# Sandwich block on one core: the scores in another order, masks first in a sum, and another head and tail

## The chip, the cores and the metric

One core of a Trainium2 chip. The metric is the device time of the whole program in microseconds; less is better. The profile comes from one execution.

## What is computed

The input x has four batches of 1024 tokens with 128 features. Each batch goes through two blocks, each with a layer norm ahead and behind (cut from the reference):

```
x = x + layernorm(attention(layernorm(x)))
x = x + layernorm(ffn(layernorm(x)))
attention: xn = layer_norm(x)*g + b; 16 heads of 64;
           scores = q k^T / 8, masked to keys k >= query; softmax; h @ w0 + b0 + residual
ffn:       gates from the first token of each batch (top 2 of 8 experts, softmax);
           x + sum over experts of gate * (x down^T) up
```

The mask is unusual: a query sees its own and the later keys.

## The kernel before

The 16 heads are worked in pairs, so with four batches there are 32 pairs (N), and the main loop has a **slot** t for each, with two slots ahead and one behind. The engines' programs are written out by hand and meet in semaphores; every engine works strictly in the order of its own program. A slot has three **stretches** g = 0, 1, 2.

For a pair, the scores are computed twice on TensorE:

- **First scores** (`score`, L506 to L520, here S0 to S8): with queries on partitions, from the high parts of q and k, into the bank pair `s_ps`. VectorE reduces each to a row's maximum (`maxima`, L883 to L896). The maxima, turned by TensorE ("m", `turn_shift`), go by DMA into `shift_row`. There is one `s_ps`: L510 makes TensorE wait for the maximum of the S before.
- **Second scores** (`score_t`, L522 to L548, here T0 to T9): with keys on partitions, three products of high and low parts (L540), the shift by a product with `pick` (L543), and the mask at the diagonal (L547). They go to two bank pairs `st[0]` and `st[1]` in turn; T of step s waits for the exponential of step s - 2. ScalarE takes the exponential (L751).
- **Weighing** (`weigh`, L550 to L565): the exponentials times v, into `po`. POOL adds the exponentials up (L408) for the denominators; TensorE sums them over partitions (`sum_up`, L567), and four small DMAs, a reciprocal on VectorE (L1033) and a way through DRAM (`spread_sums`) bring the inverse to all partitions. POOL multiplies (`normalise`, L415) and TensorE projects (L584).

S runs one or two slots ahead of T. The order of TensorE in a stretch is a string, S for a first score and T for a second; the numbers are dealt out from `S_STEPS` and `T_STEPS`:

```
S_STEPS = [(1, range(3, 6)), (1, range(6, 9)), (2, range(0, 3))]
T_STEPS = [range(0, 3), range(3, 7), range(7, 10)]
ORDER = ["STTSTS", "STTSTTS", "STTSTS"]
```

After the string come the **fills** of the stretch (`fills`, L64 to L92: the projections of q, k and v of a later pair, the turn m, the sum, the out projection, and the work of the blocks around), and then the weighings of the stretch's T.

Ahead of the loop, POOL makes all constants and masks (L333 to L369), and VectorE, ScalarE and TensorE wait for `s_const`; ScalarE and TensorE also wait for all eight small loads, that of bv last. Then come two layer norms in halves, the transposes, and the first q. Behind the loop (L843 on) the last batch goes through its last normalisations whole, 1024 columns at a time.

## Time and profile before

| what | us |
|---|---|
| median of 3 runs | 1151.55 (1151.12 to 1152.7) |
| the profiled execution | 1153.15 |
| its span | 1151.4 |
| mean granted clock of TensorE over the span | 0.962 |
| busy: TensorE (PE) | 1040.7 (90%) |
| busy: POOL | 710.2 (62%) |
| busy: VectorE (DVE) | 580.9 (50%) |
| busy: ScalarE (ACT) | 541.6 (47%) |

The span runs from the first instruction to the last; the time of an execution also holds what lies around it, 1.75 us here. A TensorE record begins when the instruction is issued and ends when its last column has left the array, so neighbours overlap. A granted clock of 1.00 is 2.4 GHz, and 0.50 is 1.2 GHz.

### The profile page before, as it was taken

The page shows a single profiled execution, that of the slowest core. Times are in us where ns is not written, and L with a number is a line of the kernel's source. Part 1 is how long each engine was busy: PE and PEld are TensorE (multiplying, and loading weights), DVE is VectorE, ACT ScalarE, POOL GpSimd, SP SyncE. Part 2 cuts the span into 40 slices and gives each one's busy share as a digit, 9 for nine tenths or more (in the row PEclk, how much of TensorE's full clock was granted, in tenths as well). Part 3 has the DMA queues.
Part 4 walks back from the last instruction along what each step waited for, and adds up shares of the span by engine and source line. Part 5 has one row for each costly group of instructions (what it writes and reads, how often), then busy time and mean ns, then how long its engine had stood idle before and what let it go on. Part 6 is the DMA issues. An engine that isn't in the chain of part 4 may idle for free.

```text
span 1151.4 us, 22786 instructions
## 1 busy us (share of the span) xinstructions
PE 1040.7 (90%) x9160; PEld 643.2 (56%) x9160; DVE 580.9 (50%) x982; ACT 541.6 (47%) x738; POOL 710.2 (62%) x505
## 2 busy tenths in 40 slices
PE   1589999999999999999999999999999999999712
PEld 1355665666566655666655665666665666565411
DVE  3445455445446556555646556455655545553122
ACT  3124554554444564654454554564454454544313
POOL 7016667666666767676666767666676666665720
PEclk9789999999999999999999999999999999999856
DMA  3000000001001000001002000000002100000120
GB/s 99 0 20 2 20 20 20 21 21 39 20 21 31 9 21 20 21 20 39 20 21 57 21 5 18 21 20 20 21 20 57 21 17 7 20 20 20 20 55 18
DMA packets 63175, 27.63 MB, mean 24 GB/s; under 512 B 40160, under 2 KB 54880, under 8 KB 63072
## 3 DMA queue, kind: packets, MB, share of 16 engines
q1 hardware_dynamic: 63072, 26.18, 9.8%
q8 instruction: 74, 1.21, 0.5%
q14 instruction: 29, 0.24, 0.1%
HBM read 23.28 MB, written 2.36 MB: 22 GB/s over the span
## 4 chain that ended last, share of the span: by engine, by line
PE 76%; DVE 8%; ACT 8%; issue 3%; POOL 2%; DMA 1%; SPq 1%; POOLq 0%; ACTq 0%; DVEq 0%
PE po L562 20%; PE st L540 16%; PE s_ps L514 8%; PE st L584 5%; PE st L543 5%; DVE least L894 4%; PE st L485 3%; ACT ring L751 3%; ACT total L751 3%; PE pp L572 3%; PE st L486 2%; PE st L487 2%; PE s_ps L518 2%; PE st L501 2%; PE st L547 2%
## 5 line engine op out<-in xcount | busy, mean ns | idle before, releaser
L408 POOL TENSOR_TENSOR total<-total,ring 128x1024 f32<-128x1024 f32 (+3 forms) x320 | 549.2, 1716 | 343.4 <-PE po L562 290.2
L894 DVE TENSOR_REDUCE least<-s_ps 128x2 f32<-128x1024 f32 (+2 forms) x320 | 318.0, 1011 | 304.3 <-PE s_ps L518 205.0
L751 ACT ACTIVATE ring<-st 128x1024 f32<-128x1024 f32 (+1 forms) x256 | 234.9, 918 | 225.6 <-PE st L543 151.4
L562 PE MATMUL po<-ring,v_sb 128*64 128x512 f32 (+3 forms) x1280 | 210.7, 467 | 0.0
L514 PE MATMUL s_ps<-k_high,q_high 64*128 64x512 f32 (+3 forms) x768 | 164.7, 440 | 20.9 <-DVE least L894 16.2
L540 PE MATMUL st<-q_low,k_high 64*128 64x512 f32 (+3 forms) x768 | 169.3, 436 | 8.4 <-DVE k_low L941 3.1
L562 PEld LDWEIGHTS po<-ring,v_sb 128*64 128x64 f32 x1280 | 89.0, 137 | 135.4 <-issue 125.7
L540 PE MATMUL st<-q_high,k_low 64*128 64x512 f32 (+3 forms) x768 | 133.7, 343 | 0.0
L540 PE MATMUL st<-q_high,k_high 64*128 64x512 f32 (+3 forms) x768 | 133.4, 342 | 0.0
L543 PE MATMUL st<-shift_row,pick 64*128 64x512 bf16 (+3 forms) x768 | 130.0, 333 | 0.0
L514 PEld LDWEIGHTS s_ps<-k_high,q_high 64*128 64x128 f32 x768 | 74.4, 189 | 70.4 <-issue 36.5
L751 ACT ACTIVATE total<-st 128x1024 f32<-128x1024 f32 x64 | 65.6, 1026 | 66.7 <-PE st L543 34.8
L540 PEld LDWEIGHTS st<-q_low,k_high 64*128 64x128 f32 x768 | 73.9, 187 | 34.7 <-ACT total L751 19.6
L415 POOL TENSOR_TENSOR o_norm<-o_raw,inv_row 128x1024 f32<-128x1024 f32 x32 | 76.0, 2376 | 14.8 <-DMA inv_row<-sums_dram 14.8
L757 ACT COPY o_raw<-po 128x512 f32<-128x512 f32 x64 | 37.4, 584 | 91.4 <-PE po L562 91.1
L540 PEld LDWEIGHTS st<-q_high,k_high 64*128 64x128 f32 x768 | 73.0, 185 | 8.1
L584 PE MATMUL st<-w_sb,o_norm 128*128 128x128 f32 x512 | 65.8, 284 | 12.0 <-POOL o_norm L415 11.9
L540 PEld LDWEIGHTS st<-q_high,k_low 64*128 64x128 f32 x768 | 73.7, 187 | 2.5
L584 PEld LDWEIGHTS st<-w_sb,o_norm 128*128 128x128 f32 x512 | 64.8, 200 | 17.9 <-issue 13.7
L543 PEld LDWEIGHTS st<-shift_row,pick 64*128 64x128 bf16 x768 | 37.6, 93 | 65.2 <-issue 62.6
L941 DVE SCALAR_TENSOR_TENSOR q_low<-st,bias_col,q_high 128x1024 fp32r<-128x1024 f32 x32 | 41.1, 1284 | 63.0 <-ACT q_high L779 63.0
L518 PE MATMUL s_ps<-mask_half,ident_half 64*128 64x128 bf16 x1024 | 72.0, 224 | 0.0
(128 smaller groups left out, 1316.5 us busy)
## 6 DMA issues: line engine op xcount, KB each, us to landing
inv_row<-sums_dram SPq DMA_DIRECT2D x64, 256.0 KB, 4.0
x_a<-x SPq DMA_DIRECT2D x4, 512.0 KB, 4.8
sums<-sums_row SPq DMA_DIRECT2D x128, 2.0 KB, 2.1
x_b<-x SPq DMA_DIRECT2D x4, 512.0 KB, 5.6
out<-res_b SPq DMA_DIRECT2D x4, 512.0 KB, 4.1
ring<-w_pairs SPq DMA_DIRECT2D x1, 1152.0 KB, 8.4
shift_row<-shift_t SPq DMA_DIRECT2D x64, 4.0 KB
w_sb<-w SPq DMA_DIRECT2D x1, 512.0 KB, 5.1
```

The costliest lines, as they stand in the source:

```text
L408: nc.gpsimd.tensor_tensor(so_far, so_far, tile_of(n, s)[:, :, col:col + w], ALU.add).then_inc(s_add, 1)
L415: nc.gpsimd.tensor_tensor(o_norm[:], o_raw[n % 2][:], inv_row[:], ALU.mult).then_inc(s_norm, 1)
L514: last = nc.tensor.matmul(s_ps[:, h, col:col + w], q_high[n % 3][rows[h], i * P:(i + 1) * P], k_high[n % 3][rows[h], k0:k0 + w], start=Tru ...
L518: last = nc.tensor.matmul(s_ps[:, h, col:col + P], ident_half[rows[h], a, :], mask_half[rows[h], a, :], start=False, stop=(a == 1))
L540: nc.tensor.matmul(dst[h], k[rows[h], keys], q[rows[h], queries], start=(q is q_low[b]), stop=False)
L543: last = nc.tensor.matmul(dst[h], pick[rows[h], :], shift_row[n % 2][rows[h], queries], start=False, stop=not diagonal)
L562: last = nc.tensor.matmul(po[h * D:(h + 1) * D, 0:w], v_sb[(n // 2) % 2][:, j, c0:c0 + D], tile_of(n, s)[:, h, col:col + w], start=(s in F ...
L584: last = nc.tensor.matmul(at("out", n, 0)[:, t * P:(t + 1) * P], o_norm[:, t * P:(t + 1) * P], w0_sb[:, n % PAIRS, :], start=True, stop=True)
L751: nc.scalar.activation(tile_of(n, s)[:, :, 0:w], st[s % 2][:, :, 0:w], ACT.Exp, scale=SCALE).then_inc(s_exp, 1)
L757: nc.scalar.copy(o_raw[n % 2][:, half * HALF:(half + 1) * HALF], po[:]).then_inc(s_o, 1)
L894: last = nc.vector.tensor_reduce(least[:, :, a:a + 1], s_ps[:, :, col:col + w], AX.X, ALU.max, negate=True)
L941: nc.vector.scalar_tensor_tensor(out=low[n % 3][:], in0=src, scalar=bias_col[:, n % PAIRS, w:w + 1], in1=high[n % 3][:].bitcast(fp32), op0 ...
```

## The change

Five things, in the order of the program:

1. **Head.** x comes in two loads; POOL makes only what the layer norm and the transposes need ahead of it, and the halves of the masks and the router's constants later; the zeros of `shift_row` come from VectorE; no engine waits for the small loads before it uses them. The first q is projected half by half as x_low comes; the first k goes to the other bank (`x = (1, 0, 1)[g]`). Pair 0's S alternate between `s_ps` and `both`, the pair of banks that `po` and `pp` now are. In slot -1 the turn m is filled ahead of the stretch's S.
2. **Order.** ORDER begins with T, and T and S alternate.
3. **Inside a T.** The masks of all its pieces come first, then the shifts, cut at the mask's edge, and then the three products.
4. **Waits.** `need` leaves out a wait of TensorE that an earlier one already implies.
5. **Tail.** Loop slot N is gone. TensorE sums the last pair's exponentials over keys with a matrix of ones (`sum_last`), VectorE inverts and multiplies, the out projection of the last two pairs is summed in the bank, and all that follows goes by halves of 512 tokens, with two output loads of half the size. POOL, not VectorE, adds the residual of batch 2.

```diff
     S_STEPS = [(1, range(3, 6)), (1, range(6, 9)), (2, range(0, 3))]
-    ORDER = ["STTSTS", "STTSTTS", "STTSTS"]
+    ORDER = ["TSTSTS", "TSTSTST", "TSTSTS"]
     RING = 5
...
         x, y = ((1, 0), (1, 0), (0, 1))[g]
+        if t == -2:
+            x = (1, 0, 1)[g]
...
+            for half in range(2):
+                sp.dma_start(x_a[:, 4 * half:4 * half + 4, :],
+                             x[bass.ds(half * HALF, HALF), :].rearrange("(t p) e -> p t e", p=P)).then_inc(s_x[half], 16)
+            for dst, src in ((ln_col[:], ln_gb), (bias_col[:], qk_bias.rearrange("a p n -> p a n"))):
+                sp.dma_start(dst, src).then_inc(s_cols, 16)
             load_weights(0, 2)
-            for dst, src in ((ln_col[:], ln_gb), (bias_col[:], qk_bias.rearrange("a p n -> p a n"))):
-                sp.dma_start(dst, src).then_inc(s_small, 16)
...
-            nc.gpsimd.memset(ident_half[:], 0.0)
-            nc.gpsimd.memset(mask_half[:], 0.0)
-            nc.gpsimd.memset(pick[:], 0.0)
-            nc.gpsimd.memset(ones[:], 1.0)
-            nc.gpsimd.memset(earlier[:], 1.0)
-            nc.gpsimd.memset(own[:], 1.0).then_inc(s_const, 1)
...
                 if count == 1:
                     low_w(0, slice(0, 2))
+            halves_of_masks()
             low_w(1, slice(2, 8))
-            pool.wait_ge(s_small, 16 * 8)
+            gate_constants()
+            pool.wait_ge(s_small, 16 * 6)
...
                 if s == 0:
-                    pe.wait_ge(s_high, 2 * n + 2)
-                reach(pe, s_max, BLOCK_STEPS * n + s)
+                    need(s_high, 2 * n + 2)
+                if n == 0:
+                    need(s_const, 4)
+                    need(s_max, s - 1)
+                else:
+                    need(s_max, BLOCK_STEPS * n + s)
+                bank = scores_of(n, s)
                 rows = [slice(h * D, (h + 1) * D) for h in range(2)]
                 for i, k0, w, col, diagonal in BLOCKS[s]:
                     for h in range(2):
-                        last = nc.tensor.matmul(s_ps[:, h, col:col + w], q_high[n % 3][rows[h], i * P:(i + 1) * P],
+                        last = nc.tensor.matmul(bank[:, h, col:col + w], q_high[n % 3][rows[h], i * P:(i + 1) * P],
                                                 k_high[n % 3][rows[h], k0:k0 + w], start=True, stop=not diagonal)
...
+                pieces = []
                 for _, j, w, col in TILES[s]:
-                    keys, queries = slice(j * P, (j + 1) * P), slice(half * HALF, half * HALF + w)
-                    dst = [st[s % 2][:, h, col:col + w] for h in range(2)]
-                    diagonal = j // 4 == half
-                    for k, q in ((k_high[b], q_low[b]), (k_low[b], q_high[b]), (k_high[b], q_high[b])):
+                    pieces.append((slice(j * P, (j + 1) * P), slice(half * HALF, half * HALF + w), col, w, j // 4 == half))
+                masked = [piece for piece in pieces if piece[4]]
+
+                for i, (_, _, col, w, _) in enumerate(masked):
+                    for a in range(2):
                         for h in range(2):
-                            nc.tensor.matmul(dst[h], k[rows[h], keys], q[rows[h], queries], start=(q is q_low[b]),
-                                             stop=False)
+                            nc.tensor.matmul(st[s % 2][:, h, col + w - P:col + w], mask_half[rows[h], a, :],
+                                             ident_half[rows[h], a, :], start=(i == 0 and a == 0), stop=False)
+                spans = [(queries.stop - P, col + w - P, P) for _, queries, col, w, _ in masked]
+                spans += [(queries.start, col, w - P * masks) for _, queries, col, w, masks in pieces if w > P * masks]
+                for i, (q0, col, w) in enumerate(spans):
                     for h in range(2):
-                        last = nc.tensor.matmul(dst[h], pick[rows[h], :], shift_row[n % 2][rows[h], queries], start=False,
-                                                stop=not diagonal)
-                    for a in range(2 * diagonal):
+                        nc.tensor.matmul(st[s % 2][:, h, col:col + w], pick[rows[h], :],
+                                         shift_row[n % 2][rows[h], q0:q0 + w], start=(i == 0 and not masked), stop=False)
+                for i, (keys, queries, col, w, _) in enumerate(pieces):
+                    for part, (k, q) in enumerate(((k_low[b], q_high[b]), (k_high[b], q_low[b]), (k_high[b], q_high[b]))):
                         for h in range(2):
-                            last = nc.tensor.matmul(dst[h][:, w - P:w], mask_half[rows[h], a, :],
-                                                    ident_half[rows[h], a, :], start=False, stop=(a == 1))
+                            last = nc.tensor.matmul(st[s % 2][:, h, col:col + w], k[rows[h], keys], q[rows[h], queries],
+                                                    start=False, stop=(part == 2 and i + 1 == len(pieces)))
                 last.then_inc(s_st, 1)
 
             def weigh(n, s):
...
+            def sum_last(half, steps):
+
+                if half == 0:
+                    need(s_max, BLOCK_STEPS * N)
+                    need(s_add, SUMS * (N - 1) + sums_before(6))
+                for s in steps:
+                    need(s_exp, STEPS * (N - 1) + s + 1)
+                    for k, (_, j, w, col) in enumerate(TILES[s]):
+                        for h in range(2):
+                            last = nc.tensor.matmul(s_ps[h * D:(h + 1) * D, half, 0:w], ones[:],
+                                                    tile_of(N - 1, s)[:, h, col:col + w], start=(s in FIRST),
+                                                    stop=(s in LAST and k + 1 == len(TILES[s])))
+                last.then_inc(s_last_sum, 1)
...
                 for g in range(3):
+                    if (t, g) == (-1, 2):
+                        fill(*fills(t, g)[0])
                     ahead, blocks = S_STEPS[g]
...
                         fill(use, bank)
                     if 0 <= t < N:
                         for s in T_STEPS[g]:
                             weigh(t, s)
-
+                            if (t, s) == (N - 1, 7):
+                                sum_last(0, (0, 6))
+
+            sum_last(1, (7, 8, 9))
             b = B - 1
...
-            pe.wait_ge(s_first, B)
-            nc.tensor.matmul(pp[:, 0:EXPERTS], first_tok[:], router_sb[:], start=True, stop=True).then_inc(s_tail, 1)
-            pe.wait_ge(s_ut_out, 2)
+            need(s_exp, STEPS * N - 1)
...
             for a in range(2):
-                last = nc.tensor.matmul(st[1][:, a, :], down_sb[:], u_t[:, a * 512:(a + 1) * 512], start=True, stop=True)
-            last.then_inc(s_tail, 1)
-            pe.wait_ge(s_dg, 2)
-            pe.wait_ge(s_upg, B)
+                need(s_last_o, a + 1)
+                for t in range(4 * a, 4 * a + 4):
...
+            last.then_inc(s_zero, 1)
+            dve.wait_ge(s_x[0], 16)
             norm_stats(0, x_a, low).then_inc(s_var, 1)
+            dve.wait_ge(s_x[1], 16)
...
+            mine = o_raw[(N - 1) % 2]
+            for a, src in enumerate((mine[:, 0:HALF], po[:])):
+                half = slice(a * HALF, (a + 1) * HALF)
+                dve.wait_ge(s_last_sum, a + 1)
+                link(nc.vector.reciprocal(u_t[:, half], s_ps[:, a, :]))
+                dve.wait_ge(s_o, 2 * N - 1)
+                dve.wait_ge(s_pv, STEPS * N - 3 * (1 - a))
+                nc.vector.tensor_tensor(mine[:, half], src, u_t[:, half], ALU.mult).then_inc(s_last_o, 1)
```

The place of the S in the middle, on TensorE, at the start of stretch 0 (L514 and L518 are S3, the rest T0 and T1; `both` is the new name for the banks of `po` and `pp`). Before:

```order
L514 MATMUL s_ps<-k_high,q_high 128x384 x2
L518 MATMUL s_ps<-mask_half,ident_half 128x128 x4
L514 MATMUL s_ps<-k_high,q_high 128x128 x2
L518 MATMUL s_ps<-mask_half,ident_half 128x128 x4
L540 MATMUL st<-q_low,k_high 128x512 x2
L540 MATMUL st<-q_high,k_low 128x512 x2
L540 MATMUL st<-q_high,k_high 128x512 x2
L543 MATMUL st<-shift_row,pick 128x512 x2
L540 MATMUL st<-q_low,k_high 128x512 x2
L540 MATMUL st<-q_high,k_low 128x512 x2
L540 MATMUL st<-q_high,k_high 128x512 x2
L543 MATMUL st<-shift_row,pick 128x512 x2
```

and in the changed kernel (L593 the shift, L598 the products, L559 and L563 S3):

```order
L593 MATMUL st<-shift_row,pick 128x512 x2
L598 MATMUL st<-q_high,k_low 128x512 x2
L598 MATMUL st<-q_low,k_high 128x512 x2
L598 MATMUL st<-q_high,k_high 128x512 x2
L559 MATMUL s_ps<-k_high,q_high 128x384 x2
L563 MATMUL s_ps<-mask_half,ident_half 128x128 x4
L559 MATMUL s_ps<-k_high,q_high 128x128 x2
L563 MATMUL s_ps<-mask_half,ident_half 128x128 x4
L593 MATMUL st<-shift_row,pick 128x512 x2
L598 MATMUL st<-q_high,k_low 128x512 x2
L598 MATMUL st<-q_low,k_high 128x512 x2
L598 MATMUL st<-q_high,k_high 128x512 x2
```

T0 has moved ahead of S3, and T1 follows S3, so S4, which comes next in both, has one T between it and S3 where it had two. Inside T0 the shift now stands first.

The end of TensorE's program, from the weighing of the last pair's step 7. Before:

```order
L562 MATMUL po<-total,v_sb 64x512 x2
L562 MATMUL po<-ring,v_sb 64x256 x2
L562 MATMUL po<-ring,v_sb 64x384 x2
L562 MATMUL po<-ring,v_sb 64x128 x2
L572 MATMUL pp<-total,ones 32x512 x4
L584 MATMUL st<-w_sb,o_norm 128x128 x16
```

and in the changed kernel (L639 is `sum_last`, L740 the out projection of pair 30):

```order
L613 MATMUL both<-total,v_sb 64x512 x2
L639 MATMUL s_ps<-total,ones 64x512 x2
L639 MATMUL s_ps<-ring,ones 64x384 x2
L639 MATMUL s_ps<-ring,ones 64x128 x2
L613 MATMUL both<-ring,v_sb 64x256 x2
L613 MATMUL both<-ring,v_sb 64x384 x2
L613 MATMUL both<-ring,v_sb 64x128 x2
L639 MATMUL s_ps<-total,ones 64x512 x2
L639 MATMUL s_ps<-ring,ones 64x256 x2
L639 MATMUL s_ps<-ring,ones 64x384 x2
L639 MATMUL s_ps<-ring,ones 64x128 x2
L740 MATMUL st<-w_sb,o_norm 128x128 x8
```

Seven matmul pairs with `ones` have come in among and behind the weighings, the small product L572 is gone, and the out projections of pairs 30 and 31 follow directly.

## Rows read from the trace of the kernel before

**Rows 1.** The page, part 4: the chain that ended last, share of the span by engine.
```profile
PE 76%; DVE 8%; ACT 8%; issue 3%; POOL 2%; DMA 1%; SPq 1%; POOLq 0%; ACTq 0%; DVEq 0%
```
**Rows 2.** Stretches: us; busy PE, PEld, DVE, ACT, POOL (count); clock; DMA; GB/s.
```profile
330.00:1020.00 690.00, 680.96 (x6169) 420.85 (x6167) 382.10 (x622) 355.43 (x478) 469.91 (x314) 1.00 0.10 23
1048.00:1051.40 3.40, 1.97 (x30) 1.42 (x27) 0.00 (x0) 2.15 (x4) 1.60 (x1) 1.00 0.00 0
1051.40:1054.80 3.40, 3.40 (x16) 3.28 (x16) 0.00 (x0) 0.00 (x0) 0.00 (x0) 0.50 0.01 2
1081.00:1151.40 70.40, 16.96 (x70) 12.04 (x70) 16.35 (x75) 16.83 (x41) 16.32 (x14) 0.60 0.11 30
```
**Rows 3.** Timeline of TensorE, slot's stretch 0: start, us, instruction, count [idle before].
```profile
320.76 0.45 PE L514 MATMUL s_ps<-k_high,q_high 64*128 64x384 f32 x2
...
324.02 0.40 PE L540 MATMUL st<-q_high,k_low 64*128 64x512 f32 x2
324.26 0.39 PE L540 MATMUL st<-q_high,k_high 64*128 64x512 f32 x2
...
325.05 0.50 PE L514 MATMUL s_ps<-k_high,q_high 64*128 64x512 f32 x2 [0.17 <-DVE least L894]
325.49 1.06 PE L572 MATMUL pp<-total,ones 128*32 128x512 f32 x8
```
**Rows 4.** Timeline of VectorE in the same stretch: the maxima of S3, S4, S5.
```profile
321.62 1.29 DVE L894 TENSOR_REDUCE least<-s_ps 128x2 f32<-128x768 f32 x2 [3.60 <-PE s_ps L518]
323.77 1.23 DVE L894 TENSOR_REDUCE least<-s_ps 128x2 f32<-128x1024 f32 x1 [0.86 <-PE s_ps L514]
325.60 1.23 DVE L894 TENSOR_REDUCE least<-s_ps 128x2 f32<-128x1024 f32 x1 [0.60 <-PE s_ps L514]
```
**Rows 5.** Timeline of stretch 1: S6, S7, T6, k fill; and S7's maximum.
```profile
301.38 0.38 PE L514 MATMUL s_ps<-k_high,q_high 64*128 64x256 f32 x2
...
304.01 0.48 PE L514 MATMUL s_ps<-k_high,q_high 64*128 64x512 f32 x2
...
305.32 0.45 PE L540 MATMUL st<-q_low,k_high 64*128 64x384 f32 x2
...
307.46 0.50 PE L485 MATMUL st<-x_low,wqk_high 128*128 128x512 f32 x1
...
304.66 1.23 DVE L894 TENSOR_REDUCE least<-s_ps 128x2 f32<-128x1024 f32 x1 [1.05 <-PE s_ps L518]
```
**Rows 6.** Timeline of stretch 2: S0, and the turn of the shifts.
```profile
312.21 0.50 PE L514 MATMUL s_ps<-k_high,q_high 64*128 64x512 f32 x2
...
316.68 0.23 PE L578 MATMUL pp<-ident_bf,shift 128*32 128x128 bf16 x1
```
**Rows 7.** Waits of TensorE from 110 to 1020 us: total, times, longest.
```profile
PE st L540 <- DVE k_low L941: 3.1, 8, 0.7
```
**Rows 8.** The head: the load of x (us to landing), then the timeline.
```profile
x_a<-x SPq DMA_DIRECT2D x1, 512.0 KB, 4.2
...
8.12 0.87 DVE L874 BATCH_NORM_STATS2 stats<-x_a 128x6 f32<-128x128 f32 x4 [8.12 <-POOL pick L367]
...
14.12 3.18 ACT L696 ACTIVATE y_a<-x_a,moments 128x128 f32<-128x128 f32 x8 [5.80 <-DMA bv_col<-bv]
...
35.53 0.50 PE L514 MATMUL s_ps<-k_high,q_high 64*128 64x512 f32 x2 [1.20 <-ACT k_high L779]
...
40.34 0.80 PE L514 MATMUL s_ps<-k_high,q_high 64*128 64x512 f32 x2 [1.32 <-DVE least L894]
...
72.97 0.50 PE L540 MATMUL st<-q_low,k_high 64*128 64x512 f32 x2 [0.43 <-ACT v_sb L783]
```
**Rows 9.** Timeline of the tail.
```profile
1094.11 0.25 DVE L1033 RECIPROCAL inv_sums<-sums 128x16 f32<-128x16 f32 x1
...
1102.26 2.34 POOL L415 TENSOR_TENSOR o_norm<-o_raw,inv_row 128x1024 f32<-128x1024 f32 x1 [14.82 <-DMA inv_row<-sums_dram]
...
1114.45 3.19 ACT L696 ACTIVATE res_b<-acc,moments 128x128 f32<-128x128 f32 x8 [21.21 <-POOL moments L384]
```

More of the change, by code:

```diff
@@ L97, in sandwich_kernel @@
     filled = {}
-    for t in range(-2, N + 1):
+    for t in range(-2, N):
         for g in range(3):
@@ L250, in sums_before, with scores_of @@
             return sum(len(TILES[k]) for k in SUMMED if k < s)
+        def scores_of(n, s):
+            return both if n == 0 and s % 2 else s_ps
         def half_of(s):
@@ L450, in _ @@
                     for s in T_STEPS[g]:
[L451 removed]
+                        if 0 <= t < N and s in SUMMED and (t, s) not in LAST_SUMS:
                             add(t, s)
@@ L483, in project @@
                 for c in range(2):
+                    if not b:
+                        need(s_xlow, c + 1)
                     dst, tokens = at(*use)[:, c * HALF:(c + 1) * HALF], slice(c * HALF, (c + 1) * HALF)
@@ L517, in score @@
                         for h in range(2):
-                            last = nc.tensor.matmul(s_ps[:, h, col:col + P], ident_half[rows[h], a, :],
+                            last = nc.tensor.matmul(bank[:, h, col:col + P], ident_half[rows[h], a, :],
                                                     mask_half[rows[h], a, :], start=False, stop=(a == 1))
@@ L653, in _ @@
                             score_t(t, s)
-                    for use, bank in fills(t, g):
+                    for use, bank in fills(t, g)[(t, g) == (-1, 2):]:
                         if bank != "pp" and 0 <= t < N:
-                            pe.wait_ge(s_exp, STEPS * t + T_STEPS[g][-1] + (bank == T_STEPS[g][-1] % 2))
+                            need(s_exp, STEPS * t + T_STEPS[g][-1] + (bank == T_STEPS[g][-1] % 2))
                         fill(use, bank)
@@ new lines, in _ @@
+            need(s_norm, N - 1)
+            for t in range(QB):
+                nc.tensor.matmul(at_half(st[0], t), o_norm[:, t * P:(t + 1) * P], w0_sb[:, (N - 2) % PAIRS, :],
+                                 start=(t % 4 == 0), stop=False)
+            for a in range(2):
+                need(s_last_o, a + 1)
+                for t in range(4 * a, 4 * a + 4):
+                    last = nc.tensor.matmul(at_half(st[0], t), o_raw[(N - 1) % 2][:, t * P:(t + 1) * P],
+                                            w0_sb[:, (N - 1) % PAIRS, :], start=False, stop=(t % 4 == 3))
+                last.then_inc(s_last_out, 1)
@@ new lines, in _ @@
+            need(s_exp, STEPS * N)
+            need(s_free[1], filled[N, 0][1])
+            for a in range(2):
+                need(s_last_u, a + 1)
+                turn_four(y_a, a, st[1][:, a, :]).then_inc(s_last_turn, 1)
+            for a in range(2):
+                half = slice(a * HALF, (a + 1) * HALF)
+                need(s_ut_out, a + 1)
+                nc.tensor.matmul(both[:, a, :], down_sb[:], u_t[:, half], start=True, stop=True).then_inc(s_last_down, 1)
+                if a == 0:
+                    need(s_first, B)
+                    nc.tensor.matmul(s_ps[:, 0, 0:EXPERTS], first_tok[:], router_sb[:], start=True, stop=True
+                                     ).then_inc(s_last_logit, 1)
@@ new lines, in _ @@
+            wait_taken(dve, "out", N - 3, 0)
+            for a, tiles in enumerate((low, high)):
+                dve.wait_ge(s_last_out, a + 1)
+                rows = acc[b % 2][:, 4 * a:4 * a + 4, :]
+                link(nc.vector.tensor_tensor(rows, st[0][:, a, :].rearrange("p (j e) -> p j e", e=E), rows, ALU.add))
+                norm_stats(2, acc[b % 2], tiles).then_inc(s_var, 1)
+            dve.wait_ge(s_xa, 16 * B)
+            for a, tiles in enumerate((low, high)):
+                dve.wait_ge(s_last_r, a + 1)
+                rows = slice(4 * a, 4 * a + 4)
+                link(nc.vector.tensor_tensor(x_a[:, rows, :], x_a[:, rows, :], y_a[:, rows, :], ALU.add))
+                norm_stats(3, x_a, tiles).then_inc(s_var, 1)
```

278 lines of the change are left out of this document (156 added, 122 removed).

## The prediction

> **What bounds the kernel now.** I began with the chain of work that ended last, to see which engine sets the time: 76% of it is TensorE, 8% VectorE's, 3% "issue" [rows 1]. Then the stages. From 330 to 1020 us TensorE has a record open 680.96 of 690 us, at a granted clock of 1.00; from 1081 us on only 16.96 of 70.40 us, at 0.60 [rows 2]. So there is a long middle in which every hundredth of a us in TensorE's own order counts, and a tail (and a head) in which it waits for others.
>
> Then one slot of the middle, 298.72 to 329.92 us, in TensorE's order of time. I read it by starts, since a matmul's record overlaps the next one's. A second score ("T", a step of score_t) of 512 columns is four products 0.24 us apart [rows 3], so 0.94 us. A first score ("S") writes the only score bank, and the next S may start only when VectorE has reduced it. In stretch 0 S3 starts at 320.76 and its maximum runs 321.62 to 322.91; S4's runs 323.77 to 325.00, and S5 starts at 325.05, 0.05 us after it; its maximum starts 0.55 us later [rows 3, 4]. That gives the loop from one S to the next: plain, 0.55 + 1.23 + 0.05 = **1.83 us**; with masks, where S7 takes 0.65 us from its start to its maximum [rows 5], **1.93 us**; with two pieces, 0.86 + 1.29 + 0.05 = 2.20 us behind the weighing, of which I take 0.16 off where a T stands ahead and hides S's weight load (0.10 off a plain S; both are estimates, the bounds are zero and 0.2). What TensorE does between two S is free up to that length, and what is missing is idle time. Before, two T lie between the first and second S (1.9 us) and one between the second and third; S stands first, so that its loop begins at once.
>
> **The change, part by part.** *The order in the middle.* Now each stretch begins with a T, and one T stands between any two S. A T lasts 0.94 to 1.05 us where a loop wants 1.2 to 1.5 us beside S's own stream, so TensorE waits twice in each stretch, and the first T comes on top, as nothing of the S chain runs beside it.
> - Stretch 0: before, 320.76 to 325.49 = 4.73 us [rows 3]. Now T0 0.99 (with a weight load behind the weighing), S3 to S4 2.04, S4 to S5 1.83, S5 to the next fill 0.44 [rows 3]: 5.30, **+0.57**. T1 and T2 lie inside.
> - Stretch 1: before, 301.38 to 307.46 = 6.08. Now T3 0.99; S6 to S7 2.00 (as S3, with one reduction of 1.23 less the hidden load); S7 to S8 1.93; then S8 and T6, which only change places: 305.32 to 307.46 = 2.14, less 0.06 for weight loads that hide behind T6's joined masks [rows 5]. 7.00 to 7.06, I take 7.03: **+0.95**.
> - Stretch 2: before, 312.21 to 316.68 = 4.47 [rows 6]. Now T7 with its masks 1.06, S0 to S1 1.73 (the plain loop less 0.10), S1 to S2 1.93, S2 to the turn 0.40: 5.12, **+0.65**.
>
> Stretch 1 comes 31 times with its S, stretches 0 and 2 30 times outside the head: 17.1 + 29.5 + 19.5 = 66.1 us. Nothing else waits for it: the exponentials lie beside it on ScalarE, POOL's sums have a slot of 31 us and use two thirds. Back comes the wait of eight T for k_low, 3.1 us in all [rows 7]: T6 now runs between VectorE's last maximum and the k fill, so k_low is early. **+63 us.**
>
> *Masks and shift first in each T.* The columns are the same: the shift row's product is cut in two where a mask stands, 128 and the rest, and two short streams add up to the long one. I cost it at zero, since a T now begins with the short bf16 weight load; in the two slots that have few or no S I give it -1 us.
>
> *Fewer waits on TensorE.* They were met already. Bounds: zero, and the whole of "issue", 3% of the span or 34 us [rows 1]. I take zero: T1 follows T0 in stretch 0 without a gap although it has two waits.
>
> *The head.* Before, VectorE's first statistics start at 8.12 us, released by POOL's masks, and ScalarE's first normalisation at 14.12 us, released by the slow load of bv [rows 8]. Now both wait for half of x: the whole was there 4.2 us after its issue at 0.8 us [rows 8], the half at about 4.3. Without bv y could have started at 11.1 (statistics and root took 3.0 us), so it starts at 7.3 rather than 14.12: 6.8 us. The first projection starts on half of x, 1.3 us more; k's projection goes to the other bank and need not wait for q_low, 2.7 us. So S0 starts at 24.3 and not at 35.53 [rows 8]. The nine S of pair 0 had one bank, and TensorE sat 1.32 us before S2 [rows 8] and about as long before most; on two banks VectorE's 1.3 us sets the pace between the fills, and the turn of the shifts goes ahead of three S: 7 us more, so T0 at about 54.3, not 72.97 [rows 8]. That is 18.7 us; slot 0's stretch 0 gives 1.1 back, since its S3 no longer runs in the wait for v: **-17.6 us**, -14 to -21.
>
> *The tail.* Before, the last pair's sums go through POOL, a gather, DRAM and back; POOL sat 14.82 us until they had landed, at 1102.26, and the acc addition came at 1108.5 [rows 9]. Now TensorE sums the exponentials itself, seven more pairs of matmuls (about 4.2 us at the weighing's pace), VectorE takes two reciprocals of 512 columns and multiplies, and the out projection ends at about 1090.5. A reciprocal of 128x16 took 0.25 us [rows 9]. Were all of it columns, 512 would take 8 us; at the pace of a maximum of 1024, 0.6 us. I take 0.15 us of the 0.25 as what any small operation costs, so 6 ns a column and 3.1 us. The first hides behind the second sum; the second is in the way: 18 us are left to gain. Then all goes by halves: three normalisations of 3.19 us [rows 9] and the statistics ahead of them overlap their halves, and each of the three rounds is some 3.5 to 4 us shorter: 11.5 us. **-29.5 us**, -25 to -31 with the bounds of the reciprocal.
> The Trainium skill (VectorE: DVE Perf Modes, First, the fixed hardware budget) says that a reciprocal is an iterative divide with a repeat count of 8. By that a column would take about eight times the 1.2 ns of a maximum's, 4.9 us for 512 (an estimate), and the tail would gain 27.5 us; the row of 16 columns can't tell this from my 3.1.
>
> **Sum.** 1151.4 + 63 - 1 - 17.6 - 29.5 = 1166.3 us of span. The profiled execution took 1153.15 us around its span of 1151.4, and the median of the runs is 1151.55, so span and median may be set equal: **1166 us**. A measurement of this kernel tells about 0.2%, 2.3 us, from no change.
>
> **The rivals.**
> 1. *TensorE gets its issue time back.* Half of its waits go, and each T opens with a cheap load. For it: 3% issue in the chain [rows 1] and a short gap at each switch between fills, weighing and scores. Against it: these gaps stand where nothing is waited for, and VectorE's loop hides what PE saves between two S. If half to all of it comes back, 17 to 30 us, the time is **1136 to 1149 us**. It decides from 17 us on. Chance 0.17.
> 2. *The clock falls in the middle.* The stretch from 1048.00 to 1051.40 had TensorE busy 1.97 of 3.40 us, at 1.00 (2.4 GHz), and the next 3.40 us were granted 0.50 (1.2 GHz) [rows 2]. Stretch 1 will have waits of about 0.3 and 0.7 us close together, some 70% busy by records. If it falls in a quarter to all of the slots, at 1.7 us each (3.40 us at half the clock do 1.70 us of work), this adds 14 to 53 us: **1180 to 1219**. Chance 0.10.
> The Trainium skill (TensorE: Matmul & The Clock Gate, Why this matters for your kernels) has it that throughput falls only after gaps of over about 3 us between bursts. By that rule this rival can't be, as no wait here comes near; the rows disagree, since the clock fell behind waits of under 1 us each.
> 3. *The order costs nothing.* If an S could start before its maximum is done, the middle would stay: 1151 - 48 = **1103 us**. The 0.05 us between a maximum's end and S5's start speak against it [rows 3, 4]. Chance 0.03.
> 4. *The two sides cancel*, middle at 1.5 us a slot: 1149 to 1154. Chance 0.05.
>
> **The numbers.** Forecast, slower at 1154 to 1180: chance 0.65, with 1166 the likeliest. Slower 0.65 + 0.10 + 0.01 = 0.76; the same 0.04; faster 0.20. The range leaves out rival 3, the lower half of rival 1 and the upper half of rival 2: 1143 to 1186.
>
> **What would show it.** A slot of 33.2 us instead of 31.2. VectorE's maxima as the releaser of two S in each stretch, TensorE idle for them some 50 us in all. S0 at about 24, the first T at 54, the last output's end about 30 us after the last weighing's shift. Slots of 31 us or less would make the order's step wrong; a granted clock under 1.00 between 100 and 1000 us would mean rival 2.

## The result, and the profile after

The changed kernel takes 1162.74 us in the median of 20 executions (1155.54 to 1163.63), the kernel before 1152.44 us (1150.11 to 1153.91): the ratio of the means is 1.0076, with a 95% interval of 1.0063 to 1.009. It is slower, by 0.8 to 0.9%, clear of the noise. The forecast was 1166 us. Of the times of the changed kernel six lie from 1155.54 to 1158.15 us (mean granted clock 0.984 to 0.985), twelve from 1162.67 to 1163.63 (0.975 to 0.977) and two between; the profiled execution is of the first group, 1155.84 us around a span of 1154.1.

The chain that ended last, by engine, answers to [rows 1]; VectorE's share has gone from 8% to 24%:
```profile
PE 71%; DVE 24%; issue 2%; ACT 2%; POOL 1%; DMA 0%; POOLq 0%; ACTq 0%
```
Two stretches of the changed kernel, with the columns of [rows 2]: the middle, where TensorE has a record open 44.5 us less than before at the same clock of 1.00, and the tail.
```profile
330.00:1020.00 690.00, 636.48 (x6079) 408.58 (x6081) 363.90 (x602) 337.27 (x451) 443.94 (x299) 1.00 0.10 23
1112.00:1154.10 42.10, 18.13 (x100) 12.39 (x96) 24.54 (x86) 16.28 (x39) 11.17 (x15) 0.67 0.09 25
```
TensorE's waits, whole span (total, times, longest). The first two lines are the waits for the maximum; the kernel before has 16.2 and 2.3 us of them. The third answers to [rows 7]:
```profile
PE s_ps L559 <- DVE least L993: 73.7, 126, 2.0
PE s_ps L559 <- DVE least L988: 11.8, 32, 2.5
PE st L587 <- DVE k_low L1042: 0.5, 2, 0.2
```
TensorE's timeline in stretch 2 of the changed kernel (T7, S0, T8, S1, T9, S2, the turn), against [rows 6], and VectorE's three maxima beside it:
```profile
303.64 0.29 PE L587 MATMUL st<-ident_half,mask_half 64*128 64x128 bf16 x4
...
304.68 0.40 PE L559 MATMUL s_ps<-k_high,q_high 64*128 64x512 f32 x2
304.92 0.29 PE L587 MATMUL st<-ident_half,mask_half 64*128 64x128 bf16 x4
...
306.40 0.49 PE L559 MATMUL s_ps<-k_high,q_high 64*128 64x512 f32 x2 [0.68 <-DVE least L993]
...
308.35 0.49 PE L559 MATMUL s_ps<-k_high,q_high 64*128 64x512 f32 x2
308.77 0.23 PE L646 MATMUL both<-ident_bf,shift 128*32 128x128 bf16 x1
```
```profile
305.12 1.23 DVE L993 TENSOR_REDUCE least<-s_ps 128x2 f32<-128x1024 f32 x1 [2.10 <-PE s_ps L559]
307.07 1.23 DVE L993 TENSOR_REDUCE least<-s_ps 128x2 f32<-128x1024 f32 x1 [0.72 <-PE s_ps L563]
```
S0's maximum ends at 306.35 and S1 starts at 306.40. The last product of T8 begins at 305.45 and lasts 0.28 us: the 0.68 us are lost. The stretch takes 308.77 - 303.64 = 5.13 us, where it took 4.47.

The head answers to [rows 8]: VectorE's first statistics behind half of x, S0, the two-bank S1, and a turn of the shifts ahead of pair 1's scores.
```profile
3.71 0.87 DVE L972 BATCH_NORM_STATS2 stats<-x_a 128x6 f32<-128x128 f32 x4 [1.70 <-DMA x_a<-x]
```
```profile
23.18 0.50 PE L559 MATMUL s_ps<-k_high,q_high 64*128 64x512 f32 x2 [1.20 <-ACT k_high L868]
23.51 0.40 PE L559 MATMUL both<-k_high,q_high 64*128 64x512 f32 x2
...
25.63 0.50 PE L559 MATMUL s_ps<-k_high,q_high 64*128 64x512 f32 x2 [1.59 <-DVE least L993]
...
38.73 0.23 PE L646 MATMUL both<-ident_bf,shift 128*32 128x128 bf16 x1 [0.69 <-POOL shift L386]
```
The tail answers to [rows 9]. No DMA and no POOL stands between the sums and the out projection; the second reciprocal and its product hold the latter up for 1.86 us:
```profile
1113.13 3.36 DVE L1157 RECIPROCAL u_t<-s_ps 128x512 f32<-128x512 f32 x1 [10.80 <-PE s_ps L639]
...
1117.13 3.35 DVE L1157 RECIPROCAL u_t<-s_ps 128x512 f32<-128x512 f32 x1
1120.52 0.69 DVE L1160 TENSOR_TENSOR o_raw<-both,u_t 128x512 f32<-128x512 f32 x1
```
```profile
1110.29 1.08 PE L613 MATMUL both<-total,v_sb 128*64 128x512 f32 x4
...
1121.27 1.16 PE L745 MATMUL st<-w_sb,o_raw 128*128 128x128 f32 x8 [1.86 <-DVE o_raw L1160]
```

**One ruler for all runs.** The turn of the shifts ("m") comes once a pair, at the end of stretch 2, 32 times. I cut each profiled execution at its second and its last turn: the head with slot 0, a middle of 30 slots, and the rest. "Plain slot" is the median distance of two turns.

| kernel | head, to the 2nd turn | middle | rest | span | plain slot |
|---|---|---|---|---|---|
| before | 98.48 | 951.61 | 101.35 | 1151.4 | 31.21 |
| changed | 77.07 | 1007.12 | 69.91 | 1154.1 | 33.25 |
| changed, again (e9) | 79.30 | 1006.95 | 69.94 | 1156.2 | 33.24 |
| e1, changed with the old order | 78.53 | 934.78 | 68.95 | 1082.3 | 30.71 |
| e2, before with the new order | 102.66 | 1023.20 | 101.61 | 1227.5 | 33.79 |
| e3, changed, half maxima | 74.27 | 920.09 | 69.35 | 1063.7 | 30.31 |
| e4, new order in stretch 1 alone | 81.90 | 964.02 | 68.99 | 1114.9 | 31.77 |
| e5, e1 with masks last | 81.18 | 951.08 | 69.75 | 1102.0 | 31.25 |
| e6, e1 with every wait | 74.33 | 935.02 | 69.89 | 1079.2 | 30.72 |
| e7, changed, one bank for pair 0 | 88.30 | 1007.18 | 68.94 | 1164.4 | 33.25 |
| e8, e1, half reciprocals | 73.78 | 934.82 | 67.39 | 1076.0 | 30.71 |
| e10, e1, shift first, masks last | 80.41 | 940.62 | 69.18 | 1090.2 | 30.93 |
| e11, e1, v in the bank of k | 73.86 | 934.73 | 69.80 | 1078.4 | 30.71 |
| e12, e1, k in the bank of q | 81.73 | 934.88 | 68.99 | 1085.6 | 30.72 |

So the small difference between the two profiled spans, 2.7 us, is a sum of large ones: -21.4 in the head, +55.5 in the middle, -31.4 behind it. The middle repeats within 0.3 us wherever its code is the same; the head does not (78.5 us in e1 and 73.8 in e8, with the same code there), which comes up under e9.

### The profile page after: what moved, and what is told of

It reads as the page before. It is cut to its first block, busy times and chain, and to the rows that moved or that the text cites. A ratio compares the mean times of both kernels' runs of the same rounds, so it can differ in the third digit from the quotient of the medians.

```text
span 1154.1 us, 23021 instructions
## 1 busy us (share of the span) xinstructions
PE 1018.9 (88%) x9564; PEld 651.5 (56%) x9564; DVE 590.6 (51%) x995; ACT 544.1 (47%) x736; POOL 701.9 (61%) x503
## 4 chain that ended last, share of the span: by engine, by line
PE 71%; DVE 24%; issue 2%; ACT 2%; POOL 1%; DMA 0%; POOLq 0%; ACTq 0%
PE both L613 22%; DVE least L993 17%; PE s_ps L559 11%; PE st L598 8%; PE st L652 5%; PE st L525 4%; DVE least L988 3%; PE st L593 3%; PE s_ps L563 3%; PE both L623 3%; PE st L526 3%; PE st L527 3%; PE st L541 2%; PE st L542 1%; PE st L543 1%
## 5 line engine op out<-in xcount | busy, mean ns | idle before, releaser
L406 POOL TENSOR_TENSOR total<-total,ring 128x1024 f32<-128x1024 f32 (+1 forms) x315 | 542.8, 1723 | 398.1 <-PE both L613 336.8
L993 DVE TENSOR_REDUCE least<-s_ps 128x2 f32<-128x1024 f32 x315 | 313.0, 1011 | 298.0 <-PE s_ps L563 176.1
L559 PE MATMUL s_ps<-k_high,q_high 64*128 64x512 f32 (+1 forms) x758 | 150.3, 409 | 88.9 <-DVE least L993 73.7
L613 PE MATMUL both<-ring,v_sb 128*64 128x512 f32 (+3 forms) x1280 | 210.7, 467 | 0.0
L598 PE MATMUL st<-q_high,k_low 64*128 64x512 f32 (+3 forms) x768 | 172.9, 447 | 0.0
L613 PEld LDWEIGHTS both<-ring,v_sb 128*64 128x64 f32 x1280 | 89.0, 137 | 134.7 <-issue 125.1
L559 PEld LDWEIGHTS s_ps<-k_high,q_high 64*128 64x128 f32 x758 | 71.2, 185 | 152.0 <-DVE least L993 120.1
L598 PE MATMUL st<-q_low,k_high 64*128 64x512 f32 (+3 forms) x768 | 132.6, 342 | 0.0
L598 PE MATMUL st<-q_high,k_high 64*128 64x512 f32 (+3 forms) x768 | 132.6, 342 | 0.0
L593 PE MATMUL st<-shift_row,pick 64*128 64x128 bf16 (+3 forms) x1152 | 116.2, 271 | 1.4 <-ACT v_sb L872 1.2
L988 DVE TENSOR_REDUCE least<-s_ps 128x4 f32<-128x1024 f32 x32 | 39.2, 1226 | 77.2 <-PE s_ps L563 77.2
L598 PEld LDWEIGHTS st<-q_high,k_high 64*128 64x128 f32 x768 | 72.3, 185 | 8.2
L598 PEld LDWEIGHTS st<-q_low,k_high 64*128 64x128 f32 x768 | 73.1, 187 | 3.2
L598 PEld LDWEIGHTS st<-q_high,k_low 64*128 64x128 f32 x768 | 73.9, 189 | 0.0
L563 PE MATMUL s_ps<-mask_half,ident_half 64*128 64x128 bf16 x1008 | 69.5, 222 | 0.0
L1042 DVE SCALAR_TENSOR_TENSOR k_low<-st,bias_col,k_high 128x1024 fp32r<-128x1024 f32 x32 | 41.0, 1282 | 55.1 <-ACT k_high L868 55.1
L613 PE MATMUL both<-total,v_sb 128*64 128x512 f32 x256 | 69.0, 618 | 0.0
```

Of the source, the lines that this page charges most:

```text
L406: nc.gpsimd.tensor_tensor(so_far, so_far, tile_of(n, s)[:, :, col:col + w], ALU.add).then_inc(s_add, 1)
L559: last = nc.tensor.matmul(bank[:, h, col:col + w], q_high[n % 3][rows[h], i * P:(i + 1) * P], k_high[n % 3][rows[h], k0:k0 + w], start=Tru ...
L563: last = nc.tensor.matmul(bank[:, h, col:col + P], ident_half[rows[h], a, :], mask_half[rows[h], a, :], start=False, stop=(a == 1))
L593: nc.tensor.matmul(st[s % 2][:, h, col:col + w], pick[rows[h], :], shift_row[n % 2][rows[h], q0:q0 + w], start=(i == 0 and not masked), st ...
L598: last = nc.tensor.matmul(st[s % 2][:, h, col:col + w], k[rows[h], keys], q[rows[h], queries], start=False, stop=(part == 2 and i + 1 == l ...
L613: last = nc.tensor.matmul(po[h * D:(h + 1) * D, 0:w], v_sb[(n // 2) % 2][:, j, c0:c0 + D], tile_of(n, s)[:, h, col:col + w], start=(s in F ...
```

## The experiments

**The order taken back, alone and the other way round.** e1 is the changed kernel with one line of the kernel before; e2 the kernel before with one line of the change.
```diff
-    ORDER = ["TSTSTS", "TSTSTST", "TSTSTS"]
+    ORDER = ["STTSTS", "STTSTTS", "STTSTS"]
```


> The changed kernel with the old order (S first, two T between the first and second S), everything else new. Theory (each stretch pays for its two waits on the score bank's maximum, 0.54, 0.82 and 0.66 us by the trace): 16 + 25 + 20 = 61 us come back, less some 3 us for the waits on k_low that return, so about 1098 us beside the changed kernel's 1155.84 to 1162.7, a slot of 31.2 us, and VectorE's maxima release TensorE for some 20 to 35 us less than half of the 85.5 us of the changed kernel. Rival (a slower clock in the middle carries the change): the granted clock would rise too, and the gain would not lie in these two waits. Rival (the joined masks or fewer waits gave time back in the middle): under 1092.

Measured: 1083.29 us, a ratio to the kernel before of 0.9411 (0.9392 to 0.943). TensorE's waits for the maxima fall from 85.5 to the 15.8 us below, at an unchanged clock of 1.00 in the middle, so the alternation costs what was said and more: 72.3 us of middle. But 1098 was expected, and 1092 named as the bound under which the joined masks (or fewer waits) give something back. It came out 9 us below that bound: a term of mine is wrong.
```profile
PE s_ps L559 <- DVE least L993: 13.3, 34, 1.7
PE s_ps L559 <- DVE least L988: 2.5, 1, 2.5
```


> The kernel before with nothing but the new order. Theory: 1152.4 + 61 - 3 = 1210 us (1205 to 1216), head and tail as before. Rival (the order only costs so much together with the joined masks, or the joined masks took back part of it): a middle that differs from the changed kernel's slot of 33.24 us by over 0.2 us.

Measured: 1228.44 us, ratio 1.0668 (1.0653 to 1.0682), 12 us above the top of my bracket. The plain slot is 33.79, not 33.24. Read together the four kernels are almost additive: the new order costs 2.58 us a slot with the old T and 2.54 with the new one; the new T saves 0.50 with the old order and 0.54 with the new. What I had booked as one term of +2.17 was two.

**Is it the maximum?** e3 keeps the new order and halves what VectorE reads.
```diff
-    last = nc.vector.tensor_reduce(least[:, :, a:a + 1], bank[:, :, col:col + w], AX.X, ALU.max,
+    last = nc.vector.tensor_reduce(least[:, :, a:a + 1], bank[:, :, col + w // 2:col + w], AX.X, ALU.max,
```


> The changed kernel, new order, but each of VectorE's maxima reads only half of its columns (the other half is left out, and the exponential's scale is a quarter, which costs no time). A maximum of 1024 columns takes 1.23 us, one of 512 about 0.7, so the loop from S to S goes from 1.83 to about 1.3 us, less than one S and one T of TensorE's own. Theory (the wait for the maximum is what the alternation costs): nearly all of the waits on the score bank go, 2.5 us a slot, so a slot of 30.7 to 30.9 us and about 1080 us (1075 to 1090). Rival (alternation costs by weight loads, by the masks' place or by the clock): the time stays over 1100 us.

Measured: 1065.45 us, a plain slot of 30.31, and a maximum of 0.69 us. The groups of VectorE, before this cut and behind it (busy us, mean ns), and TensorE's wait that is left of 73.7 us:
```profile
L993 DVE TENSOR_REDUCE least<-s_ps 128x2 f32<-128x1024 f32 x189 | 231.7, 1226 | 162.4 <-PE s_ps L559 121.9 <-PE s_ps L563 40.5
```
```profile
L993 DVE TENSOR_REDUCE least<-s_ps 128x2 f32<-128x512 f32 x189 | 131.0, 693 | 173.1 <-PE s_ps L559 132.7 <-PE s_ps L563 40.4
```
```profile
PE s_ps L559 <- DVE least L993: 8.0, 33, 1.4
```
The same alternating order costs nothing that shows once the loop from S to S is short enough; it even ends 0.4 us a slot under the old order with whole maxima (the old order with half maxima was not run, and has a wait of 0.27 us in each slot itself). Weight loads and clock are out as causes of the 2.5 us, since both are as before here. No run alternates with S first, so it is open how much of the 2.5 us lies in the leading T and how much in the single T between two S.

**Stretch by stretch.** e4 has the new order in stretch 1 alone.
```diff
-    ORDER = ["TSTSTS", "TSTSTST", "TSTSTS"]
+    ORDER = ["STTSTS", "TSTSTST", "STTSTS"]
```


> The changed kernel with the new order in stretch 1 alone, the old one in stretches 0 and 2. Theory: the stretches' prices add up, so the old-order kernel plus 31 x 0.82 = 25 us, about 1098 + 25 - 3 = 1120 us. Rival (the cost sits in the slot as a whole, for instance in the clock or in a wait that moves from stretch to stretch): not the old-order kernel plus 20 to 28 us.

Measured: 1115.93 us, 32.6 over e1, where 20 to 28 was the bracket; in the profiles 29.2 us of middle, 1.06 us a plain slot (and 3.4 us in the head, of which slot 0's stretch 1 explains 1.1; the rest varies by itself). The prices do add up by stretch: with the new T, TensorE's timelines give 4.62 to 5.27 for stretch 0 (+0.65), 5.84 to 6.90 for stretch 1 (+1.06) and 4.31 to 5.13 for stretch 2 (+0.82), together 2.53. My 0.82 for stretch 1 was the difference to the kernel before, old T included, and so too small for this comparison: again the term that was two.

**What the new T gives.** e5 is e1 with the inner order of T as before, e6 e1 with all waits back, e10 e1 with the shift row first but whole and the masks last. The edit of e6, in `need`; those of e5 and e10 rewrite the loops inside a T:
```diff
-            if count > made.get(semaphore, 0):
+            if count > 0:
```


> The old-order kernel (1083.3 us, a plain slot of 30.70 us where the kernel before has 31.21) with the inner order of each T as before: keys' products first, the shift row whole, masks last and apart. Theory (masks and shift first, joined, are what takes 0.51 us off each slot, since a T then opens with a short weight load and the two masks of a pair share their loads): a slot of 31.2 us and 1083 + 16 = 1099 us. Rival (the waits that are left out do it): a slot of 30.7 us and 1083 us. In between: both.

> The old-order kernel with every wait of TensorE issued again, also those that an earlier one covers. Theory (they were met already and cost nothing on the path): 1083 us within 2, a slot of 30.70 us. Rival (TensorE gets its issue time back by the waits left out): a slot of up to 31.2 us, up to 1099 us, and more 'issue' in the chain.

> The old-order kernel with the shift row first in each T but whole, and the masks last and apart, as before. It parts the two halves of what took 0.5 us off each slot. Theory (half of it is that a T without masks now ends with a 4-byte product, behind which the next weight load hides, half is the joined masks): a slot of 30.9 to 31.1 us, a middle of 941 to 947 us, the time some 1090 to 1096 us. Rival (all of it is the joined masks): 31.25 us, 951 us, 1101 us. Rival (all of it is the shift row's place): 30.7 us, 935 us, 1083 us.

Measured: e5 1101.7 us (0.9544, 0.9524 to 0.9563), e6 1086.05 (0.9408, 0.9384 to 0.9431, with e1's interval inside), e10 1091.68 (0.9469, 0.9454 to 0.9485). The middle of e5 is 951.08 us, that of the kernel before 951.61: the inner order of T is the whole of it, and the waits left out are worth nothing (935.02 against 934.78; e6's median is 2.8 us over e1's, but its five times lie in two groups, at 1081 and at 1086 to 1087, which comes up under e9). e10 stands between, 10.5 of 16.3 us by the shift row's place, 5.8 by the joined masks. Where it comes from shows in stretch 0 of the kernel before and of e1: TensorE at T0 and T2, and the weight load (PEld) of T2.
```profile
290.19 0.48 PE L540 MATMUL st<-q_low,k_high 64*128 64x512 f32 x2
...
292.49 0.50 PE L540 MATMUL st<-q_low,k_high 64*128 64x512 f32 x2
...
292.49 0.18 PEld L540 LDWEIGHTS st<-q_low,k_high 64*128 64x128 f32 x2 [0.37 <-ACT total L751]
```
```profile
297.50 0.38 PE L593 MATMUL st<-shift_row,pick 64*128 64x512 bf16 x2
...
299.69 0.39 PE L593 MATMUL st<-shift_row,pick 64*128 64x512 bf16 x2
...
299.69 0.10 PEld L593 LDWEIGHTS st<-shift_row,pick 64*128 64x128 bf16 x2 [0.40 <-ACT total L838]
```
T0, T1 and S4 together take 292.49 - 290.19 = 2.30 us before and 2.19 in e1. T2 starts with a weight load that no stream covers (TensorE's weight load stood idle 0.37 and 0.40 us ahead of it); in bf16 it is 0.10 us instead of 0.18, and the 4-byte one comes while the shift row streams. T6, which has two masked pieces, shows both parts: 1.42 us before (305.32 to 306.74), 1.32 in e10 (315.84 to 317.16) by the shift row's place, and 1.26 in e1 (312.45 to 313.71) with the masks joined as well.

**The head.** e7 puts pair 0's first scores in one bank; e12 gives k's first projection the bank of q's.
```diff
-            return both if n == 0 and s % 2 else s_ps
+            return s_ps
```


> The changed kernel, new order, with pair 0's first scores all in one bank, so that each waits for the maximum of the one before. Theory (the second bank lets VectorE's 1.2 us set the pace instead of some 1.8 to 1.9 us a step, outside the fills): the first T comes 3 to 6 us later than at 48.89 us, and the time is 3 to 6 us above the changed kernel's (1159 to 1169 us), in both of its groups of times. Rival (the head waits for the fills, the exponentials and v, not for the bank): under 2 us.

Measured: 1168.62 us (1.0142, 1.0126 to 1.0159) beside 1162.74, 5.9 us more. The profiles differ by 10.3 us: 11.2 more in the head, 1.0 less behind the middle; the first T starts at 60.12 us, 11.2 later and not 3 to 6. S1 now starts 2.45 us behind S0, where it was 0.33:
```profile
25.71 0.80 PE L559 MATMUL s_ps<-k_high,q_high 64*128 64x512 f32 x2 [1.96 <-DVE least L993]
```
By the medians the bank is worth its 3 to 6 us. The profile shows more because its clock fell to half (1.2 GHz) at 24.5 us, where in the profile of the changed kernel it first fell at 41.3. Whether the single bank's idle time brought that is not shown: e4, e5 and e10 have both banks, and their clock fell at 25.1 to 26.0 us.


> The old-order kernel with pair 0's k projection in the bank that q has just filled, as before, so that it waits until q_low is made. Theory (that wait was worth 2.7 us before S0): S0 starts 2 to 3 us later than the 23 us of the changed kernel, and the time is 1 to 3 us above 1083.3 us, unless the clock's fall in the head moves with it. Rival (k_high and k_low on ScalarE and VectorE set S0's start anyway): no difference over 0.5 us at S0.

> The old-order kernel with pair 0's k projection in the bank of its q projection, as before the change. (The run before this one, named for the same bank, moved v and not k: k and v share a bank there, and S0 stayed at 23.15 us.) Theory: k now waits for q_low as in the kernel before, where that wait was 2.5 us, so S0 starts 2 to 3 us later, at 25 to 27 us, and the time is 1 to 5 us over the old-order kernel's 1083.3, since the clock has more idle time in front of it. Rival (VectorE's maxima or the fills set the head's end, not S0): S0 later, but the first turn of the shifts and the time the same within 1 us.

e11 did not test what I wrote: the line that I edited moves pair 0's v, not k. S0 stayed at 23.15 us and the time at 1080.12 (0.9401, 0.9378 to 0.9425), so v's bank doesn't matter. e12 moves k, by
```diff
-            x = (1, 0, 1)[g]
+            x = (1, 1, 0)[g]
```
Measured: 1087.55 us (0.9448, 0.9436 to 0.9461), 4.3 over e1 and 7.4 over e11; the heads are 81.73, 78.53 and 73.86 us, so that part of the difference is the head's own variation. The wait for q_low is back, and S0 starts at 26.96, 4.0 later than in e1:
```profile
22.83 0.80 PE L525 MATMUL st<-x_low,wqk_high 128*128 128x512 f32 x1 [2.52 <-DVE q_low L1042]
```

**The tail's reciprocal.** e8 is e1 with the two reciprocals over 256 columns; the other 256 are left out.
```diff
-    link(nc.vector.reciprocal(u_t[:, half], s_ps[:, a, :]))
+    link(nc.vector.reciprocal(u_t[:, a * HALF:a * HALF + 2 * P], s_ps[:, a, 0:2 * P]))
```


> The old-order kernel with the two last reciprocals over 256 columns instead of 512 (the other half of the last pair's factors is left out: stale numbers stand there). They took 3.36 us each. Theory (6.4 ns a column and little else): 1.7 us each; the second one is in the way, so the stretch from the last weighing to the end is 1.5 to 1.9 us shorter, and the first gives nothing, as it lies beside the second sum. Rival (a fixed cost is most of it): over 2.5 us each.

Measured: 1.76 us each, so 1.60 us for 256 columns more, 6.2 ns a column and 0.16 fixed; the rest of the program is 67.39 us, against 68.95 to 69.89 in e1 and e6, 1.6 to 2.5 less. The first one was not quite free: the second starts 6.29 us behind the weighing of step 7 (1034.67 us in e8), where it took 6.84 in the changed kernel (1110.29 to 1117.13), so 0.5 us of the gain is the first one's.
```profile
1040.96 1.76 DVE L1157 RECIPROCAL u_t<-s_ps 128x256 f32<-128x256 f32 x1 [0.96 <-PE s_ps L639]
```

**The changed kernel again, for its second group of times.**


> The changed kernel once more, for the second of its two groups of times (about 1163 us beside 1156, the mean granted clock 0.976 beside 0.985). If this execution falls in the slower group, theory (TensorE's clock falls a first time at 21 to 24 us, in the head, as in the profiles of the runs at 0.976 to 0.978): the middle from the second to the last turn of the shifts is 1007 us in either group, the clock is 1.00 from 100 to 1000 us, and all the time is in the head. Rival (the clock falls in the middle, on the new waits): the middle is 5 to 8 us longer. If it falls in the faster group, it repeats the profile that is there.

This execution took 1157.93 us, so it was not of the group near 1163. It is still 2.1 us longer in its span than the first, and 2.2 us of that is the head: S0 starts at 24.05 us for 23.18, and from 20 to 30 us the view has a clock of 0.83, against 1.00 in the first (the first profile's line, then this one's):
```profile
20.00:30.00 10.00, 6.10 (x45) 4.13 (x43) 7.43 (x8) 3.25 (x3) 3.16 (x5) 1.00 0.00 0
```
```profile
20.00:30.00 10.00, 7.21 (x31) 4.99 (x29) 5.96 (x5) 2.23 (x2) 3.14 (x5) 0.83 0.00 0
```
In all three profiles with this middle (the two and e7, at a mean clock of 0.977) the middle is 1007.0 to 1007.2 us. The kernels made from e1 were profiled in both groups. Those at a mean clock of 0.975 to 0.977 (e4, e5, e10) have heads of 80.4 to 81.9 us, of which at most 1.1 is their other code in slot 0; those at 0.984 to 0.987 (e6, e8, e11) have 73.8 to 74.3. From 20 to 30 us, e10 and then e6:
```profile
20.00:30.00 10.00, 7.20 (x31) 5.13 (x29) 5.96 (x5) 2.52 (x3) 3.14 (x5) 0.75 0.00 0
20.00:30.00 10.00, 6.17 (x43) 4.17 (x42) 7.15 (x7) 3.24 (x3) 3.19 (x5) 1.00 0.00 0
```
The clock of e4, e5 and e10 first falls at 25.1 to 26.0 us (later than the 21 to 24 that I had expected), that of e6, e8 and e11 at 41.2 to 41.6. So a half clock early in the head goes with some 6 us more of it, and is the likely source of the group near 1163. That group of the changed kernel was not itself profiled, and what makes the clock fall there in one execution and not in the next stays open.

## Why the prediction was right, and where it was not

By pieces of the ruler, my terms were: middle 17.1 + 28.5 + 18.9 for 30, 30 and 29 stretches, less 3.1 and 0.5, so +60.8; head -17.6 + 1.6 for slot 0's other two stretches, so -16.0; rest -29.5 - 0.5, so -30.0.

- **The order in the middle: +60.8, measured +55.5.** The mechanism and its places held: two waits on the maximum in each stretch, the next S 0.05 us behind the maximum's end, and no loss where the maximum is short (e3). Stretch by stretch 0.57, 0.95 and 0.65 against +0.54, +0.82 and +0.66; stretch 1 was mis-sized: the leading T3 took 0.93 us for my 0.99, and S8 with T6 1.99 for 2.14 less the 0.03 to 0.06 that I gave the joined masks. Thirty times 2.17 less 2.04 is 3.9 us. The eight slots in which T had waited for k_low grew by 1.3 to 1.5 us where most others grew by 2.0, and so gave back about 4.8 and not 3.1. The idle time in these waits was put at some 50 us and is 85.5, of which 68.5 lie from 110 to 1020 us; the forecast read the stretches and not that total, so it did not suffer.
- **"Masks and shift first in each T: I cost it at zero." This step failed.** It gives 0.50 to 0.54 us a slot, 16.3 us in the middle (e1 against e5) and 18.4 us in the medians. I had seen the short bf16 load, and then set it to nothing; part of the effect stood in the order's term all the same, since that term was worked out for T as it is now, with its masks and short load. So the net forecast survived, and those for e1 and e2, where the two come apart, missed by 15 and 18 us. The order alone costs 2.5 us a slot, 72 us of middle.
- **Fewer waits: zero, measured zero** (e6). Rival 1 named the waits and the cheap load together. The waits gave nothing; the inner order of T did give 16 us, at the edge of rival 1's 17, but the order's own price was as much higher than my term.
- **Head: -16.0, measured -21.4 and -19.2.** S0 at 23.18 for 24.3, the first T at 48.89 for 54.3. The parts that I told (6.8 + 1.3 + 2.7 us ahead of S0, 7 behind it) add up to 17.8, and the sum has 18.7 for the first T: 0.9 us stand on no row. The wait of 2.5 us that k's bank saves is shown by e12, the second bank by e7; the loads by halves are read from the timeline alone (statistics at 3.71 us for 8.12). Most of the surplus is the clock: three of the fills between S0 and the first T ran at half pace before, 2.6 to 2.7 us each, and take 1.5 now, 3.5 of the 5.4 us. I had no term for that, and as e9 shows it is not sure to come.
- **Tail: -30.0, measured -31.4.** From the last turn to the end of the out projection it is 38.2 us, 58.4 before, so 20.2 less for my 18; what follows takes 31.7 us for 42.9, 11.2 less for my 11.5. The reciprocal took 3.36 us for my 3.1. The Trainium skill (VectorE: DVE Perf Modes, First, the fixed hardware budget) gives a repeat count of 8 for a reciprocal, which I had made 4.9 us (the estimate is mine, the page gives no time); 6.2 ns a column is about five times a maximum's 1.2, so the measurement decides for the smaller.
- **Rival 2, a falling clock in the middle**, did not happen: 1.00 from 330 to 1020 us with 1.0 us of idle time in each stretch 1, in waits of 0.30 and 0.69. In the head and the tail the clock did fall: 0.83 from 30 to 50 us and 0.67 behind 1112 us in the changed kernel, and 0.60 in the tail before [rows 2]. The Trainium skill (TensorE: Matmul & The Clock Gate, Why this matters for your kernels) warns of long idle gaps between bursts of matmuls only, and by that rule rival 2 was out as well. The trace agrees for the middle, where no wait was over 0.7 us; it does not for the fall at 1051.40 us in the kernel before [rows 2], behind waits of under 1 us.
- **The sum:** span 1154.1 against 1166.3, 5 us each from middle and head and 1 from the tail. All three pieces came out on the same side, so that of the 14.9 us by which I had the span grow only 2.7 are there in the profile. The median is 3 us under the forecast, because the median of this kernel lies 7 us over its profiled execution, which I did not expect: for the kernel before the two agree. The pieces and the way they work are right; that the median came out this close to 1166 is luck.

Of both kernels and all that was run with whole results, the fastest are e11 at 1080.12 us and e1 at 1083.29, which their intervals do not tell apart: the new head, T and tail with the old order.

## What to carry to other kernels

When two engines hand one buffer back and forth, write down the loop (producer, start of the consumer, consumer, 0.05 us) and lay about as much independent work between two uses as the loop is long; an even alternation looks tidier and here loses 2.5 us in each slot of 31. Price each edit by itself, also where its effect is needed to size another: a term that quietly holds two edits can give the right total and mislead in every other combination. Where a chain of products begins behind a wait or behind another kind of work, let the one with the shortest weight load come first.

## What was unexpected of the hardware

The views print a granted clock of 1.00 also for the time ahead of the first record of the clock in the trace. That record begins at 20.28 us in e1, at 20.80 in the first profile of the changed kernel, at 22.92 in e9, at 33.42 in e12 and at 34.23 in the kernel before, each time with the full clock (2.4 GHz). Ahead of it a product of 128x512 comes every 0.43 us from the first projection on, the pace that the kernel before has at a granted clock of 0.50 (from 49.50 to 51.20 us); behind it, every 0.23. In the changed kernel:
```profile
20.09 0.63 PE L525 MATMUL st<-x_low,wqk_high 128*128 128x512 f32 x1
20.51 0.53 PE L526 MATMUL st<-x_high,wqk_low 128*128 128x512 f32 x1
20.88 0.40 PE L527 MATMUL st<-x_high,wqk_high 128*128 128x512 f32 x1
21.11 0.40 PE L525 MATMUL st<-x_low,wqk_high 128*128 128x512 f32 x1
```
So these first projections run at the half clock, and the 1.00 that a view has there, also in the means above, is no measurement; the starts of the records tell the pace. S0 moves with that instant (22.92, 23.18 and 24.05 us in the first three); with what follows in the head it makes heads of 73.8 to 78.5 us for one code. A saving of idle time near such a point can be worth more, or less, than its length: in e12 k's projection starts 2.8 us later than in e1 (22.83 for 20.07), and S0 4.0 us later.
